# Early scatter and gather blocks, runs of four rows, a flag store in two, and half of the scattered rows added by TensorE in the second dense stage

## The chip, the cores and the metric

The kernel runs on one core of one Trainium2 chip. The metric is the device time of one execution in microseconds, the median of several runs. The kernel before takes 4722.6 us (three runs, 4721.01 to 4727.16).

## The reference, cut to what matters

Four graph layers run on 100,000 nodes of 64 features and 50,000 edges (`src`, `dst`, `edge_weight`, 32 edge features); every layer ends in a residual sum and a layer norm. Everything is float32.

```python
x = _layernorm(x + L0(x, ...))   # segment sum, max, mean of edge features by src, then a two-layer MLP
x = _layernorm(x + L1(x, ...))   # two rounds of a graph convolution by dst, two heads, mean over the heads
x = _layernorm(x + L2(x, ...))   # agg = segment_sum(vals * x[dst], src);  agg @ W.T + b
x = _layernorm(x + L3(x, ...))   # support = x @ W, normed messages from dst to src, + bias
# the second round of L1, for each head k:
#   out_k  = propagate(relu_1_k @ weight[0, k])
#   root_k = x @ root_weight[1, k]
#   out_k  = relu(out_k + root_k + bias[1, k]);   the result is the mean over the two heads
```

## The kernel before, in words

The edges are kept in two orders, by `dst` (order D) and by `src` (order S). Work on edges goes in 98 blocks (`NB`) of 512 edges (`TB = 4` tiles of `P = 128`). Work on nodes goes in 60 chunks (`CHUNKS`) of 128 x 13 nodes (`ITEMS = 13`) and a tail. A segment sum is a scan along the sorted edges on VectorE; only the last edge of every segment has its sum written to the row of its node in a table in DRAM (`m0`, `m1`, `m23`), by an indirect DMA. Rows of nodes without edges are prefilled (`fill_rows`).

The program is a row of stages, each a block of five engine programs with a barrier and a clearing of semaphores behind it (`Build.clear`, L162). In order of time: setup and the sort by `src` (`sort_phase`), `totals_phase`, `edge_mlp_phase`, `first_norm_phase`, `message_phase` "p1", `conv_phase`, `root_norm_phase` (the second dense stage), `message_phase` "p3", `norm_message_phase`, `two_norms_phase`.

An edge stage (edge MLP, p1, convolution, p3, norm message) takes its rows by indirect DMAs that GpSimd issues, four to a block of 512 edges, into a ring of four blocks; PE turns them, VectorE scans them, and ScalarE's queue stores the results in DRAM. A dense stage (first norm, root norm, two norms) scatters the stored rows: SP loads blocks into a staging ring of four (`stage_rows`, L2045), GpSimd issues four indirect DMAs to a block (`scatter_rows`, L2055) and raises `landed` for block n-2 after it has issued block n. ScalarE's queue holds each chunk's load of the table until enough blocks have landed (`hold_scattered`, L2077), by a count computed in `tables_phase` and `sort_phase`. `root_norm_phase` goes from the last node to the first (`Order.block_at`, `chunk_at`), the other two forward.

In `root_norm_phase` the order of work on an engine is written out by `chunks(eng, stage0, stage1, ...)`: step K does stage n of chunk K-n, in the order of the list. ScalarE's list is `chunks(act, load, None, pack, turned_rows, load_messages, square, deviation, store)`, so that in step K it does `load(K)`, `pack(K-2)`, `turned_rows(K-3)`, `load_messages(K-4)`, `square(K-5)`, `deviation(K-6)`, `store(K-7)`. PE's is `chunks(pe, turn, product)`: `turn(K)`, then `product(K-1)`. VectorE's is `chunks(dve, root_sum, variance, rows_out)`. `load` fetches the node rows, `pack` copies them together, `turn` transposes them on PE (L2162), `turned_rows` brings the transposed rows to SBUF (L2259), `product` multiplies them with the root weights of both heads in halves of 8 and 5 items (L2174), `load_messages` fetches the scattered rows `ms` of the chunk, 128 x 13 x 128 numbers, 832 KB (L2267), and `root_sum` adds `ms` to the products (L2189) and applies the two relus (L2191, L2195). A PE half waits until VectorE has read the same half of the chunk before (`pre_ready`).

Of the kernel before, what the change touches and what calls it, by code (L numbers as in the profile page):

```python
# [172 lines left out]
class OwnRows:  # L173


    def __init__(self, b, ctx):
        self.key = b.sb("key_own", [P, NT], I32, ctx)
        self.w = b.sb("w_own", [P, NT], F32, ctx)
        self.attr = b.sb("attr_own", [P, NT, A], F32, ctx)
        self.joined = b.sb("joined", [P, 2, QT, EROW], F32, ctx)  # L180
        self.key_in = b.sem("own_key_in")
        self.attr_in = b.sem("own_attr_in")


def setup_phase(b, g, src, dst, w, attr, own, weights):

    nc = b.nc
    with ExitStack() as c:
# [9 lines left out]
        digit_i = b.sb("digit_i", [P, NT], I32, c)  # L198
        digit_j = b.sb("digit_j", [P, 2, NT], I32, c)
# [22 lines left out]
        with nc.Block() as block:  # L222
            @block.gpsimd
            def _(pool):
# [4 lines left out]
                pool.wait_ge(made, 7)  # L229
# [9 lines left out]
                pool.wait_ge(made, 12)  # L239
# [61 lines left out]
            def _(dve):  # L301
# [9 lines left out]
                dve.wait_ge(made, 7)  # L311
                nc.vector.tensor_copy(g.iota16[:, :], iota_i[:, :])
                nc.vector.tensor_copy(g.pos[:, :], pos_i[:, :])
                dve.wait_ge(loaded, 16 * 20)
# [48 lines left out]
            def _(pe):  # L363
                pe.wait_ge(made, 12)
# [281 lines left out]
def tables_phase(b, g, o, rows, cols, kept=None):  # L646
# [5 lines left out]
    with ExitStack() as c:  # L652
# [26 lines left out]
        with nc.Block() as block:  # L679
# [19 lines left out]
            def _(dve):  # L699
# [30 lines left out]
                nc.vector.tensor_scalar(many[:, 1:2], many[:, 0:1], float(NB), None, ALU.min).then_inc(many_ready, 1)  # L730
# [31 lines left out]
def totals_phase(b, g, o, count, fills=()):  # L762
# [6 lines left out]
    with ExitStack() as c:  # L769
# [33 lines left out]
        with nc.Block() as block:  # L803
            @block.sync
# [137 lines left out]
ROW_AT, PIECES_AT, GOT_AT = 12, 42, 55  # L942
# [3 lines left out]
def edge_mlp_phase(b, g, o, rows, from_i, out, fill, od, table):  # L946
# [4 lines left out]
    with ExitStack() as c:  # L951
        got = b.sb("mlp_got", [P, 4, TB, EROW], F32, c)
# [17 lines left out]
        got_in = [b.sem(f"mlp_got_in{q}", c) for q in range(4)]  # L970
# [14 lines left out]
        with nc.Block() as block:  # L985
            @block.gpsimd
            def _(pool):
# [27 lines left out]
                for blk in range(NB):  # L1015
                    q = blk % 4
                    node_step(blk)
                    if blk >= 4:
                        pool.wait_ge(turned_ready, blk - 3)
                        pool.wait_ge(kept_ready, blk - 3)  # L1020
                    for i in range(TB):
                        at = blk * TB + i
                        nc.gpsimd.indirect_dma_start(  # L1023
                            got[:, q, i, :], None, rows[:, :], bass.IndirectOffsetOnAxis(ap=from_i[:, at:at + 1], axis=0),
                            bounds_check=limit, oob_is_err=False).then_inc(got_in[q], 16)
                pool.wait_ge(t.row_in, 16)
                pool.wait_ge(t.got_in, 16)
                for q in range(4):
                    pool.wait_ge(got_in[q], 16 * TB * quads_seen(q))

            @block.sync
            def _(sp):
# [7 lines left out]
                sp.wait_ge(t.put_ready, 1)  # L1040
                sp.dma_start(t.put_rows, t.put[:, :]).then_inc(t.put_stored, 16)
                quads(sp, (0, load))
                sp.wait_ge(t.put_stored, 16)
                sp.wait_ge(t.table_ready, 1)
                sp.dma_start(table.rearrange("(p n) c -> p n c", p=ND_P), g.fill_nd[:, :, :]).then_inc(t.stored, 16)
                sp.wait_ge(t.stored, 16)

            @block.tensor
            def _(pe):
# [6 lines left out]
                def turn_attr(blk, q, turn):  # L1056
                    s = q % 2
                    pe.wait_ge(got_in[q], 16 * TB * (turn + 1))
                    if blk >= 2:
                        pe.wait_ge(cat_ready, blk - 1)  # L1060
                    for i in range(TB):
                        ins = nc.tensor.transpose(turned[:, s, i * P:(i + 1) * P],
                                                  got[:, q, i, 0:A], g.ident[:, :])
# [40 lines left out]
            def _(act):  # L1104
                def keep(blk, q, turn):
                    at = bass.ds(blk * TB, TB)
                    act.wait_ge(got_in[q], 16 * TB * (turn + 1))
                    nc.scalar.activation(o.get[:, at], got[:, q, :, A], ACT.Copy)
                    nc.scalar.activation(o.w[:, at], got[:, q, :, A + 1], ACT.Copy).then_inc(kept_ready, 1)
# [14 lines left out]
                def mark(blk, q, turn):  # L1124
# [4 lines left out]
                    nc.scalar.activation(stage[:, s, :, D + 1], g.pos[:, at], ACT.Copy).then_inc(marked_ready, 1)  # L1129

                def store(blk, q, turn):
# [3 lines left out]
                    act.dma_start(out[bass.ds(blk * (TB * P), TB * P), :].rearrange("(i p) c -> p i c", p=P), stage[:, s]  # L1135
                                  ).then_inc(sent[s], 16)

                def fill_part(blk, q, turn):
                    fill_rows(act, fill, blk, filled)
                quads(act, (0, keep), (0, keep_most), (1, relu), (2, mark), (3, store), (3, fill_part))  # L1140
                act.wait_ge(filled, 16 * NB)
# [202 lines left out]
def sort_phase(b, g, o, from_i, fill, own, e_rows):  # L1344
# [8 lines left out]
    with ExitStack() as c:  # L1353
# [60 lines left out]
        with nc.Block() as block:  # L1414
            @block.gpsimd
            def _(pool):
# [6 lines left out]
                nc.gpsimd.iota(g.node_pos_i[:, :], [[1, wide]], base=0, channel_multiplier=wide).then_inc(node_counted, 1)  # L1423
# [15 lines left out]
            def _(act):  # L1439
# [3 lines left out]
                for q in range(4):  # L1443
                    t, to = slice(q * QT, (q + 1) * QT), own.joined[:, q % 2]
                    if q >= 2:
                        act.wait_ge(joined_out[q % 2], 16)
# [7 lines left out]
                for n, stride in enumerate([1 << k for k in range(6, -1, -1)] + [1 << k for k in range(inside - 1, -1, -1)]):  # L1454
# [6 lines left out]
                    else:  # L1461
# [3 lines left out]
                act.dma_start(o.flags[1:(NB - 1) * wide + 1].rearrange("(r n) -> r n", n=wide), same[0:NB - 1, :]  # L1465
                              ).then_inc(stored, 16)
# [3 lines left out]
                act.wait_ge(stored, 16 * 3)  # L1470
                for q in range(2):
                    act.wait_ge(joined_out[q], 16 * 2)
# [161 lines left out]
def message_phase(b, g, o, name, table, width, factor_at, weight, out, bias=None, scale_out=False, saved=None, also=None, fill=None):  # L1634
# [6 lines left out]
    with ExitStack() as c:  # L1641
# [26 lines left out]
        with nc.Block() as block:  # L1668
# [142 lines left out]
def conv_phase(b, g, o, rows, table, out):  # L1811
# [5 lines left out]
    with ExitStack() as c:  # L1817
# [37 lines left out]
        def rows_of(dram, blk):  # L1855
            return dram[bass.ds(blk * (TB * P), TB * P), :].rearrange("(i p) c -> p i c", p=P)

        with nc.Block() as block:
            @block.gpsimd
            def _(pool):  # L1860
# [11 lines left out]
                for q in range(4):  # L1872
                    pool.wait_ge(got_in[q], 16 * TB * quads_seen(q))

            @block.sync
            def _(sp):
# [15 lines left out]
                quads(sp, (0, load), (1, load_rows))  # L1892

# [151 lines left out]
def stage_rows(sp, g, o, rows, staged, staged_in, sent):  # L2045

    for n in range(NB):
        s, blk = n % RING, o.block_at(n)
        if n >= RING:
            sp.wait_ge(sent[s], 16 * TB * (n // RING))  # L2050
        sp.dma_start(staged[:, s], rows[blk * TB * P:(blk + 1) * TB * P, :].rearrange("(i p) c -> p i c", p=P)
                     ).then_inc(staged_in[s], 16)


def scatter_rows(nc, pool, o, table, staged, staged_in, sent, landed):  # L2055


    limit = pool.to_reg(N - 1)

    def wait_for(n):  # L2060
        pool.wait_ge(sent[n % RING], 16 * TB * (n // RING + 1))
        pool.sem_inc(landed, 1)  # L2062
    for n in range(NB):
        s = n % RING
        pool.wait_ge(staged_in[s], 16 * (n // RING + 1))
        for i in range(TB):
            at = o.block_at(n) * TB + i
            nc.gpsimd.indirect_dma_start(table[:, :], bass.IndirectOffsetOnAxis(ap=o.put_i[:, at:at + 1], axis=0),  # L2068
                                         staged[:, s, i, :], None, bounds_check=limit, oob_is_err=False
                                         ).then_inc(sent[s], 16)  # L2070
        if n >= 2:
            wait_for(n - 2)
    for n in range(NB - 2, NB):
        wait_for(n)
# [10 lines left out]
def root_norm_phase(b, g, o, x, rows, msgs, out):  # L2085
# [907 lines left out]
```

## Time and profile before

| what | before |
|---|---|
| median of 3 runs | 4722.6 us |
| the profiled execution | 4721.23 us, its span 4719.2 us |
| busy: PE, DVE, ACT, POOL | 2468.1, 2843.0, 871.8, 3218.5 us |
| DMA | 837.03 MB, 177 GB/s over the span; 611332 of 984375 packets under 512 B |

The span runs from the first to the last instruction that the profiler recorded, and the profiled execution's own time is 2.0 us more. Stages are told apart by the tiles that their instructions name: the edge MLP lies at 290 to 851 us, the first norm at 851 to 1402, p1 to 1931, the convolution to 2498, the root norm to 3085, p3 to 3614, the norm message to 4153 and the two norms to the end. No engine is busy for the whole span, so the page's shares don't say what a stage waits for; that has to be read stage by stage.

### The profile page before, as it was taken

Reading aid. Unit: us, or ns where it says so; the run is one execution under the profiler, and the core shown is the slowest. Engines: PE = TensorE matmul, PEld = TensorE weight load, DVE = VectorE, ACT = ScalarE, POOL = GpSimd, SP = SyncE. Lnnn points to the kernel's source line nnn. Section 1 sums busy time; section 2 is a strip of 40 time slices with the busy share of each in tenths; the row PEclk is TensorE's granted clock in tenths of the full one; section 3 lists DMA queues with packets and bytes.
Section 4 is the critical chain, followed back from the end, with each engine's and each line's share of the span. In section 5 each row is a group of like instructions: output and inputs, shape, how many; then the busy total and the mean of one; then the engine's idle time right before and its main releaser. Section 6 shows DMA issues by size and latency. Waiting matters only on the chain. (4 is left out here: it accounts for less than half of the span.)

```text
span 4719.2 us, 49161 instructions
## 1 busy us (share of the span) xinstructions
PE 2468.1 (52%) x8374; PEld 1606.5 (34%) x8374; DVE 2843.0 (60%) x5023; ACT 871.8 (18%) x2123; POOL 3218.5 (68%) x3177
## 2 busy tenths in 40 slices
PE   1148777455543333456565656645554554645554
PEld 0025455222221111244444444434443443422222
DVE  5879689344544444456567898944443665636566
ACT  1013333111110000122223333300000111112222
POOL 1047777677767777677766777467776777767775
PEclk9985555676765555677887777755555555566777
DMA  5525555566655655688887888657776899968887
GB/s 165 194 54 130 121 134 124 145 199 195 201 175 142 153 151 153 126 135 144 139 148 238 278 273 264 212 144 175 177 175 138 149 147 138 158 201 286 283 285 244
DMA packets 984375, 837.03 MB, mean 177 GB/s; under 512 B 611332, under 2 KB 777198, under 8 KB 983497
## 3 DMA queue, kind: packets, MB, share of 16 engines
q10 hardware_dynamic: 560330, 520.79, 34.8%
q0 software_dynamic: 101504, 110.91, 18.3%
q1 hardware_dynamic: 322428, 204.11, 16.3%
q8 instruction: 36, 0.59, 0.1%
q14 instruction: 77, 0.63, 0.0%
HBM read 452.12 MB, written 399.28 MB: 180 GB/s over the span
## 5 line engine op out<-in xcount | busy, mean ns | idle before, releaser
L1681 POOL DMA_INDIRECT p_got<-x,p_get x784 | 788.9, 1006 | 327.5 <-issue 218.5
L1023 POOL DMA_INDIRECT mlp_got<-e_rows,from_i x392 | 403.2, 1029 | 320.6 <-issue 316.4
L1735 PE MATMUL p_turned<-ident,p_msg 128*64 128x128 f32 x784 | 203.3, 415 | 582.9 <-DVE p_msg L1774 582.9
L2068 POOL DMA_INDIRECT m<-l_staged,S_put_i_table x392 | 405.4, 1034 | 145.3 <-issue 111.5
L2068 POOL DMA_INDIRECT m<-l_staged,D_put_i_table x392 | 400.7, 1022 | 150.5 <-issue 112.7
L1869 POOL DMA_INDIRECT conv_pair<-sums,conv_get x392 | 394.0, 1005 | 158.1 <-issue 114.3
L2068 POOL DMA_INDIRECT m<-t_staged,S_put_i_table x392 | 403.3, 1029 | 144.4 <-issue 108.5
L2493 POOL DMA_INDIRECT n_got<-sums,n_get x392 | 396.6, 1012 | 139.5 <-issue 117.0
L2174 PE MATMUL l_root_ps<-root,l_xt 128*128 128x256 f32 (+1 forms) x846 | 300.4, 523 | 209.9 <-DVE l_pre L2195 209.9
L1735 PEld LDWEIGHTS p_turned<-ident,p_msg 128*64 128x64 f32 x784 | 105.1, 158 | 630.2 <-issue 490.7
L2174 PEld LDWEIGHTS l_root_ps<-root,l_xt 128*128 128x128 f32 (+1 forms) x846 | 217.9, 272 | 296.1 <-issue 241.5
L2353 PE MATMUL l_both<-l_x,ident 128*128 128x512 f32 (+1 forms) x242 | 167.4, 786 | 266.4 <-DMA l_m<-m 238.2
L2687 PE MATMUL t_both<-t_x,ident 128*128 128x512 f32 (+1 forms) x242 | 173.3, 813 | 248.0 <-DMA t_m<-m 230.7
L2561 PE MATMUL n_res<-l3w,n_tot 64*128 64x64 f32 x784 | 189.9, 421 | 210.8 <-DVE n_tot L2611 210.8
L2561 PEld LDWEIGHTS n_res<-l3w,n_tot 64*128 64x128 f32 x784 | 174.2, 325 | 252.2 <-issue 219.2
L1706 ACT ACTIVATE p_feats<-p_got 128x256 f32<-128x256 f32 x196 | 81.6, 416 | 964.5 <-DMA p_got<-x,p_get 964.5
L1785 DVE TENSOR_TENSOR_SCAN p_tot<-p_flags,p_tot,p_turned 64x512 f32<-64x512 f32 x196 | 248.3, 1267 | 0.1
L2364 DVE TENSOR_REDUCE l_stat<-l_both 128x13 f32<-128x832 f32 (+1 forms) x61 | 61.9, 1015 | 285.2 <-PE l_both L2353 285.2
L2004 DVE SCALAR_TENSOR_TENSOR conv_stage<-conv_res,D_root_table,root_b 128x128 f32<-128x128 f32 x392 | 109.8, 343 | 181.6 <-DMA conv_rows<-conv_stage 180.6
L1083 PEld LDWEIGHTS mlp_res<-w,mlp_hid 128*128 128x128 f32 x784 | 182.2, 320 | 95.7 <-issue 95.7
L1765 DVE TENSOR_SCALAR S_end_root_table<-p_got 128x4 f32 (+1 forms) x98 | 18.4, 188 | 309.4 <-DMA p_got<-x,p_get 309.4
L1940 PE MATMUL conv_pt<-ident,conv_pair 128*128 128x128 f32 x392 | 82.1, 346 | 227.9 <-DVE conv_pair L1974 227.9
(411 smaller groups left out, 5953.8 us busy)
## 6 DMA issues: line engine op xcount, KB each, us to landing
m<-fill ACTq DMA_DIRECT2D x390, 256.0 KB
l_m<-m ACTq DMA_DIRECT2D x60, 832.0 KB
t_m<-m ACTq DMA_DIRECT2D x60, 832.0 KB
x<-l_row ACTq DMA_DIRECT2D x60, 442.0 KB
l_x<-x ACTq DMA_DIRECT2D x60, 442.0 KB
m<-fill_m SPq DMA_DIRECT2D x60, 429.0 KB
l_m<-m ACTq DMA_DIRECT2D x60, 429.0 KB
x<-l_row ACTq DMA_DIRECT2D x60, 429.0 KB
```

Source lines behind the costliest of these rows:

```text
L1023: nc.gpsimd.indirect_dma_start(got[:, q, i, :], None, rows[:, :], bass.IndirectOffsetOnAxis(ap=from_i[:, at:at + 1], axis=0), bounds_check ...
L1083: ins = nc.tensor.matmul(res[:, s, i * D:(i + 1) * D], hid[:, s, i * P:(i + 1) * P], g.w2[:, :], start=True, stop=True)
L1681: nc.gpsimd.indirect_dma_start(got[:, q, i, :], None, table[:, :], bass.IndirectOffsetOnAxis(ap=get[:, at:at + 1], axis=0), bounds_check=l ...
L1735: ins = nc.tensor.transpose(turned[:, s, i * P:(i + 1) * P], msg[:, s, i, :], g.ident[:, :])
L1785: nc.vector.tensor_tensor_scan(tot[:, s, :], flags[:, s, :], turned[:, s, :], tot[:, 1 - s, TB * P - 1:TB * P], ALU.mult, ALU.add).then_in ...
L1869: nc.gpsimd.indirect_dma_start(pair[:, q, i, 0:D], None, table[:, :], bass.IndirectOffsetOnAxis(ap=get[:, at:at + 1], axis=0), bounds_chec ...
L2068: nc.gpsimd.indirect_dma_start(table[:, :], bass.IndirectOffsetOnAxis(ap=o.put_i[:, at:at + 1], axis=0), staged[:, s, i, :], None, bounds_ ...
L2174: ins = nc.tensor.matmul(root_ps[0:p, i * 2 * D:(i + m) * 2 * D], xt[0:m * D, s % 2, i // 2 * p:(i // 2 + 1) * p], g.root1[0:m * D, 0:m * ...
L2353: ins = nc.tensor.matmul(both[0:p, s, a * D:e * D], g.ident[0:p, 0:p], part[0:p, s, a:e, 0:D], start=start, stop=not start)
L2493: nc.gpsimd.indirect_dma_start(got[:, q, i, :], None, sums[:, :], bass.IndirectOffsetOnAxis(ap=get[:, at:at + 1], axis=0), bounds_check=li ...
L2561: ins = nc.tensor.matmul(res[:, s, i * D:(i + 1) * D], tot[:, s, i * P:(i + 1) * P], weight[:, :], start=True, stop=True)
L2687: ins = nc.tensor.matmul(both[0:p, s, a * D:e * D], g.ident[0:p, 0:p], part[0:p, s, a:e, 0:D], start=start, stop=not start)
```

## The change

- **Early scatters.** The staging ring lives through the whole kernel (class `Scatter`). The edge stage ahead of each dense stage stages six blocks at the end of SP's list and issues the 16 scatters of four of them (`EARLY = 4`) at the end of GpSimd's, where it used to wait for its gathers. The dense stage goes on from the fifth. In order D the four early blocks are 88 to 85, stored some time before the end, then 97 to 89 follow (`LATE = 9`), and the counts of blocks that a chunk waits for are raised to match.
- **Early gathers.** The first three blocks of the edge MLP's gathers (`AHEAD = 3`) are issued in `totals_phase`, and the ring has eight blocks in place of four; the loops of ScalarE and SP there are written out.
- **Runs of four rows.** A block of 512 rows in DRAM is laid out `(p i)` in place of `(i p)`, so a partition's four rows lie together; `g.place` holds the new row numbers.
- **Fills moved.** The edge MLP fills both parts of `m1`; p1 and p3 fill `m23`; the norm message fills nothing.
- **Flag store in two.** The sort's store of 97 rows of flags becomes one of 96 and one of 1; the joined edge rows go out in eight pieces, not four.
- **Root norm.** `product` waits for `ms` and adds its first half (head 0) to the products with identity matmuls; VectorE adds only head 1.

```diff
@@ root_norm_phase, PE: product
                 hold(pe, xt_ready, k + 1, g.pe_tick)
+                hold(pe, m_in[s], arrived(k, s), g.pe_tick)
                 for h, (a, e) in enumerate(halves(n)):
                     if old(k, 1):
                         hold(pe, pre_ready, 2 * k - 1 + h, g.pe_tick)
...
-                                               g.root1[0:m * D, 0:m * 2 * D], start=True, stop=True)
+                                               g.root1[0:m * D, 0:m * 2 * D], start=i % 4 == 0, stop=False, skip_group_check=True)
+                    for i in range(a, e, 4):
+                        m = min(4, e - i)
+                        to = root_ps[0:p, i * 2 * D:(i + m) * 2 * D].rearrange("p (n f) -> p n f", f=2 * D)
+                        ins = nc.tensor.matmul(to[:, :, 0:D], g.ident[0:p, 0:p], ms[0:p, s, i:i + m, 0:D],
+                                               start=False, stop=True, skip_group_check=True)
@@ root_norm_phase, VectorE: root_sum
-                    nc.vector.tensor_tensor(z, z, ms[0:p, s, a:e], ALU.add).then_inc(z_ready, 1)
+                    nc.vector.tensor_tensor(z[:, :, D:2 * D], z[:, :, D:2 * D], ms[0:p, s, a:e, D:2 * D], ALU.add
+                                            ).then_inc(z_ready, 1)
@@ class Scatter
+    def begin(self, nc, pool):
+        limit = pool.to_reg(N - 1)
+        for n in range(EARLY):
+            self.scatter(nc, pool, limit, n)
+
+    def go_on(self, nc, pool):
+        limit = pool.to_reg(N - 1)
+        for n in range(EARLY, NB):
+            self.scatter(nc, pool, limit, n)
+            for k in range(n - 1) if n == EARLY else (n - 2,):
+                self.land(pool, k)
+        for n in range(NB - 2, NB):
+            self.land(pool, n)
+
+    def stage_rest(self, sp):
+        for n in range(EARLY + 2, NB):
+            self.stage(sp, n)
@@ Order.block_at
-        return NB - 1 - n if self.backward else n
+        if not self.backward:
+            return n
+        if n < EARLY:
+            return NB - 1 - LATE - n
+        return NB - 1 - (n - EARLY if n < EARLY + LATE else n)
@@ norm_message_phase (conv_phase and edge_mlp_phase alike), POOL and SP
-                for q in range(4):
-                    pool.wait_ge(got_in[q], 16 * TB * quads_seen(q))
+                early.begin(nc, pool)
...
                 quads(sp, (0, load), (2, load_flags))
+                for n in range(EARLY + 2):
+                    sp.wait_ge(sent[n % 2], 16 * (n // 2 + 1))
+                    early.stage(sp, n)
@@ totals_phase
+            if first is not None:
+                @block.gpsimd
+                def _(pool):
+                    limit = pool.to_reg(EP - 1)
+                    for blk in range(AHEAD):
+                        first.gather(nc, limit, blk)
@@ conv_phase, rows_of (the other stores and the staging loads alike)
-            return dram[bass.ds(blk * (TB * P), TB * P), :].rearrange("(i p) c -> p i c", p=P)
+            return dram[bass.ds(blk * (TB * P), TB * P), :].rearrange("(p i) c -> p i c", p=P)
@@ sort_phase, ScalarE
-                act.dma_start(o.flags[1:(NB - 1) * wide + 1].rearrange("(r n) -> r n", n=wide), same[0:NB - 1, :]
-                              ).then_inc(stored, 16)
+                for a, e in ((0, 96), (96, NB - 1)):
+                    act.dma_start(o.flags[a * wide + 1:e * wide + 1].rearrange("(r n) -> r n", n=wide), same[a:e, :]
+                                  ).then_inc(stored, 16)
```

## Rows read from the trace of the kernel before

**Rows 1.** Windows by stage: from:to us, length, each engine's busy us, PEclk, DMA.

```profile
851.00:1402.00 551.00, 283.80 (x484) 127.20 (x484) 251.69 (x305) 80.65 (x244) 405.40 (x392) 0.72 0.62 188
...
2498.00:3085.00 587.00, 357.14 (x1269) 262.48 (x1269) 511.27 (x668) 198.12 (x427) 400.73 (x392) 0.76 0.78 253
```

**Rows 2.** Waits, whole span: waiter <- releaser: us in total, times, longest.

```profile
ACT l_sq L2410 <- POOLq L2062: 413.2, 52, 39.4
...
DVE conv_stage L2004 <- DMA conv_rows<-conv_stage: 180.6, 70, 8.1
...
POOL m L2068 <- issue: 332.7, 1092, 0.3
```

**Rows 3.** Timeline of the root norm, two chunks: start, us, engine, line, what.

```profile
2699.13 0.34 ACTq L2267 DMA_DIRECT2D l_m<-m  x1
...
2705.55 1.23 DVE L2189 TENSOR_TENSOR l_root_ps<-l_root_ps,l_m 128x1024 f32<-128x1024 f32 x1 [1.11 <-DMA l_m<-m]
...
2708.00 0.34 ACTq L2267 DMA_DIRECT2D l_m<-m  x1
...
2708.39 4.93 PE L2174 MATMUL l_root_ps<-root,l_xt 128*128 128x256 f32 x14 [4.00 <-DVE l_pre L2195]
...
2713.25 0.98 PE L2162 MATMUL l_xt_ps<-ident,l_packed 128*128 128x128 f32 x7
...
2714.36 1.23 DVE L2189 TENSOR_TENSOR l_root_ps<-l_root_ps,l_m 128x1024 f32<-128x1024 f32 x1
...
2716.96 0.79 ACT L2259 ACTIVATE l_xt<-l_xt_ps 128x768 f32<-128x768 f32 x1
...
2717.35 0.34 ACTq L2267 DMA_DIRECT2D l_m<-m  x1
```

**Rows 4.** Timeline of the root norm, its start and its end.

```profile
2506.87 1.73 PE L2162 MATMUL l_xt_ps<-ident,l_packed 128*128 128x128 f32 x7 [1.15 <-ACT l_xt L2259]
...
2520.91 1.23 DVE L2189 TENSOR_TENSOR l_root_ps<-l_root_ps,l_m 128x1024 f32<-128x1024 f32 x1 [25.46 <-DMA l_m<-m]
...
2522.71 0.35 ACTq L2267 DMA_DIRECT2D l_m<-m  x1
...
2527.71 1.23 DVE L2189 TENSOR_TENSOR l_root_ps<-l_root_ps,l_m 128x1024 f32<-128x1024 f32 x1 [0.20 <-DMA l_m<-m]
...
3075.48 0.81 DVE L2189 TENSOR_TENSOR l_root_ps<-l_root_ps,l_m 32x640 f32<-32x640 f32 x1
```

**Rows 5.** Groups by line: what, xcount | busy us, mean ns | idle before.

```profile
L2174 PE MATMUL l_root_ps<-root,l_xt 128*128 128x256 f32 (+1 forms) x846 | 300.4, 523 | 209.9 <-DVE l_pre L2195 209.9
...
L2687 PE MATMUL t_both<-t_m,ident 128*128 128x512 f32 (+1 forms) x242 | 162.0, 765 | 0.0
...
L2189 DVE TENSOR_TENSOR l_root_ps<-l_root_ps,l_m 128x1024 f32<-128x1024 f32 (+1 forms) x121 | 124.0, 1024 | 57.3 <-DMA l_m<-m 56.7 <-PE l_root_ps L2174 0.2 <-issue 0.2
```

**Rows 6.** Tiles: xcount: ns min/median/max, first and last start in us.

```profile
L1023 POOL DMA_INDIRECT mlp_got<-e_rows,from_i x392: 992/997/1904, 290.9 to 829.0; - x196
...
L2068 POOL DMA_INDIRECT m<-l_staged,S_put_i_table x392: 982/982/1819, 856.2 to 1378.8; - x196
...
L1869 POOL DMA_INDIRECT conv_pair<-sums,conv_get x392: 991/997/1272, 1932.0 to 2471.0; - x196
...
L2068 POOL DMA_INDIRECT m<-t_staged,S_put_i_table x392: 977/982/1825, 4161.7 to 4683.2; - x196
```

**Rows 7.** Timeline at the ends of sort, convolution and norm message; start of p3.

```profile
262.63 0.21 DVE L1631 TENSOR_SCALAR S_blocks<-sort_many_ps 1x61 int32<-1x61 f32 x1
...
271.42 0.34 SPq L806 DMA_DIRECT2D S_tot_flags<-S_flags_dram  x1
...
2480.07 3.67 SPq L758 DMA_DIRECT2D conv_factors<-D_factors_dram  x2
...
3086.25 0.48 DVE L1754 MEMSET p_tot<- 64x512 f32 x1 [3.57 <-PEq L167]
...
4136.73 9.63 SPq L758 DMA_DIRECT2D n_flags<-S_flags_dram  x3
```

More of the change, by code:

```diff
@@ L1808, in _, with conv_phase @@
                 quads(dve, (0, messages), (1, scan), (2, finish))
-def conv_phase(b, g, o, rows, table, out):
+def conv_phase(b, g, o, rows, table, out, early):
     nc = b.nc
@@ L1892, in _ @@
                 quads(sp, (0, load), (1, load_rows))
+                for n in range(EARLY + 2):
+                    if n < EARLY:
+                        sp.wait_ge(sent[o.block_at(n) % 2], 16 * (o.block_at(n) // 2 + 1))
+                    else:
+                        for s in range(2):
+                            sp.wait_ge(sent[s], 16 * TURNS)
+                    early.stage(sp, n)
             @block.scalar
@@ L2042, in old @@
     return not isinstance(k, int) or k >= (RING if lag is None else lag)
-def stage_rows(sp, g, o, rows, staged, staged_in, sent):
-    for n in range(NB):
-        s, blk = n % RING, o.block_at(n)
-        if n >= RING:
[L2050 to L2063, printed above, removed]
+EARLY = 4
@@ new lines, with __init__, stage, scatter @@
+LATE = 9
+class Scatter:
+    def __init__(self, b, name, o, rows, table, width, ctx):
+        self.o, self.rows, self.table = o, rows, table
+        self.staged = b.sb(name + "_staged", [P, RING, TB, width], F32, ctx)
+        self.staged_in = [b.sem(f"{name}_staged_in{s}") for s in range(RING)]
+        self.sent = [b.sem(f"{name}_sent{s}") for s in range(RING)]
+        self.landed = b.sem(name + "_landed")
+    def stage(self, sp, n):
+        s, blk = n % RING, self.o.block_at(n)
+        if n >= RING:
+            sp.wait_ge(self.sent[s], 16 * TB * (n // RING))
+        sp.dma_start(self.staged[:, s], self.rows[blk * TB * P:(blk + 1) * TB * P, :].rearrange("(p i) c -> p i c", p=P)
+                     ).then_inc(self.staged_in[s], 16)
+    def scatter(self, nc, pool, limit, n):
@@ L2082, in hold_scattered, with root_norm_phase @@
     eng.sem_inc(tick, 1)
-def root_norm_phase(b, g, o, x, rows, msgs, out):
+def root_norm_phase(b, g, o, x, early, msgs, out):
     nc = b.nc
@@ L2434, in _, with norm_message_phase @@
                     act.wait_ge(stored[s], 16 * (CHUNKS // RING + (s == CHUNKS % RING)))
[L2437 removed]
+def norm_message_phase(b, g, o, rows, sums, weight, bias, out, early):
     nc = b.nc
@@ L2513, in _ @@
                 quads(sp, (0, load), (2, load_flags))
+                for n in range(EARLY + 2):
+                    sp.wait_ge(sent[n % 2], 16 * (n // 2 + 1))
+                    early.stage(sp, n)
             @block.scalar
@@ L2630, in _, with two_norms_phase @@
                 quads(dve, (3, messages), (1, add), (2, variance), (4, scan), (5, finish))
-def two_norms_phase(b, g, o, x, rows, msgs, out):
+def two_norms_phase(b, g, o, x, early, msgs, out):
     nc = b.nc
```

193 lines of the change are left out of this document (101 added, 92 removed).

## The prediction

> **What bounds the kernel now.** I read the windows by stage first, then the waits, then the timeline of the stage whose inner order the change touches, then the ends of the stages. The reader is to see two kinds of stage. Most are bounded by GpSimd, which issues 392 indirect DMAs in each: 982 ns [rows 6] and an issue gap of 0.3 us (332.7 us over 1092, [rows 2]) make a pitch of 1.29 us for scatters, 1.30 us for gathers (997 ns). In the first norm 392 scatters span 856.2 to 1378.8, 5.35 us for each block of four [rows 6], and ScalarE waits for the count of landed blocks, 413.2 us in 52 waits [rows 2]. There a scatter issued earlier moves the end of the stage.
>
> The root norm is different. Its scatters are done 60 us before it ends, and VectorE is busy 511 of 587 us [rows 1]. Sixty chunks lie between 2520.91 and 3075.48 [rows 4], 9.24 us each. VectorE's own work is some 8.8 us a chunk (2705.55 to 2714.36 without a wait, [rows 3]); the rest is waits for the load of `ms`. The timeline shows why that load is late: it is issued at 2699.13 and used at 2705.55 after a wait of 1.11 us, so it takes about 6.4 us; the next goes out at 2708.00, the next at 2717.35, 0.39 us after `turned_rows` has begun at 2716.96 [rows 3]. Each load of `ms` stands in ScalarE's list behind `turned_rows` of the chunk after it.
>
> **The root norm, the term that decides.** The new wait sits in front of `product(k)` on PE. Behind it in PE's list is `turn(k+2)`; for that waits ScalarE's `turned_rows(k+2)`; and behind this, in the same step of ScalarE's list, is `load_messages(k+1)`. So `ms` of chunk k+1 is asked for only when `ms` of chunk k has landed and PE has multiplied it. Before, `product(k)` needed only VectorE's reading of chunk k-1, so that `load_messages(k+1)` went out while chunk k was still being used, or even earlier; in [rows 3] PE multiplies at 2708.39 a chunk whose load was issued 0.39 us before. With the wait, one load is in flight at a time and nothing of the chain overlaps it. One round of the new chain:
>
> - the load of `ms`, issue to landing: 5.0 us (2522.71 to 2527.71, VectorE waiting, [rows 4]) to 6.4 us [rows 3]. With fewer loads and stores per microsecond than now I take the near end, 5.3 us;
> - `product`: 300.4 us over 60.4 chunks is 5.0 us [rows 5], about the 4.86 us from 2708.39 to the turn at 2713.25 [rows 3];
> - the identity matmuls: the trace has none here, but `two_norms_phase` sends the same 13 x 64 columns from a table of the same width through the identity: 162.0 us over 60.4 chunks, 2.7 us [rows 5];
> - `turn`: 0.98 us in [rows 3], 1.73 us at PE's half clock in [rows 4]; I take 1.3 us. PE together 9.0 us;
> - from `turn` to the next issue: 0.1 us and the 0.39 us seen between 2716.96 and 2717.35, with semaphores some 0.7 us.
>
> The sum is 5.3 + 9.0 + 0.7 = 15.0 us a chunk against 9.24. VectorE's shorter add (half of 2.05 us a chunk [rows 5], about 1.0 us saved) doesn't enter: VectorE has 7.8 us of work in 15. Nor does the rest of ScalarE's list, since VectorE's step for chunk k ends about 14 us after `ms` of chunk k landed, ahead of the next landing and of the `turned_rows` that waits for PE. Over 60 chunks that is 60 x (15.0 - 9.24) = +346 us. Bounds: PE wholly at its full clock with a load of 5.0 us gives 12.2 us a chunk, +178 us; PE wholly at its half clock gives 17.5 us, +496 us (the turn's 1.73 to 0.98 is a ratio of 1.77; with 9.0 us in the middle between the levels, 6.5 and 11.5 us). The granted clock was 0.76 in this stage and 0.72 in the first norm, whose PE also idles for each load [rows 1], which is why I stay in the middle.
>
> The Trainium skill, DMA: Bandwidth & Descriptors, Rules for kernel authors, says to issue a DMA early, compute, and wait on its semaphore late. This edit does the opposite with a wait in an in-order queue; the sum above is what that costs here.
>
> **Early blocks.** The price is POOL's time behind the last gather, and each stage has its own SP list in front of it. A barrier costs 3.57 us of idle time [rows 7].
> - Sort: 8.8 us lie between VectorE's last instruction at 262.63 and the next stage at 271.42, where a barrier alone takes 3.6 [rows 7]. The rest waits for the flag store; split into 96 rows and one I take it as hidden: -5 us (bounds 0 and -5.2).
> - Early gathers: 12 x 1.30 = -15.6 us; they fit into the totals stage, 271.4 to the first gather at 290.9 [rows 6, 7]. If VectorE bounds the edge MLP instead, 0.
> - Edge MLP into first norm: the last gather ends at 830.0 and the 17th scatter of the next stage starts at 856.2 + 21.4 = 877.6, 47.6 us later [rows 6]. After: 16 scatters (20.8 us) at once, a barrier (3.6), a small start (about 1): 25.4. That is -22 us (0 to -26). SP's loads end with the gathers there, so staging is not late.
> - Norm message into two norms: SP's last flag load ends at 4146.4 [rows 7], 10 us behind the last gather, and the staging stands behind it. Staging 2.5 us, 20.8 us of scatters, barrier and start: the 17th scatter at 4173.5 in place of 4161.7 + 21.3 = 4183.0 [rows 6]. -9.5 us (+5 to -20). Without fills this stage's gathers may also run nearer their pitch: -5 us (0 to -9).
> - Convolution into root norm: SP's last load ends at 2483.7 [rows 7]; staging and 20.8 us of scatters hold the barrier until about 2510, where the stage now ends at 2498: +11 us (0 to +14). The root norm needs six landed blocks for its first chunk, four of them early, and its first chunk starts about as far behind the barrier as now (22 us): 0. The gathers of the convolution span 1932.0 to 2471.0 [rows 6], 30 us over 392 x 1.30, and VectorE waits 180.6 us for its stores of `conv_rows` [rows 2] ahead of the work that frees the gathers' ring. Runs of 2 KB in place of 512 B should land these sooner; I take half, -15 us (0 to -30).
> - p1 and p3 keep their gathers, fills and barriers; longer store runs: -4 us together (0 to -8). The second fill in the edge MLP is hidden by its gathers, 0 (0 to +15).
>
> **The sum.** -5 - 15.6 - 22 - 9.5 - 5 + 11 - 15 - 4 = -65 us outside the root norm, +346 inside: +281. From the profiled execution's 4721.2 us this is 5002 us; the median of the runs shown is 1.4 us above that execution.
>
> **Rivals.**
> - *Half clock.* PE idles for 6 us before every burst and is granted half its clock throughout: 17.5 us a chunk, 5152 us. The granted 0.72 of the first norm, which idles 4 us in 9, speaks against all of it. The Trainium skill, TensorE: Matmul & The Clock Gate, HAM oscillation, describes just this: a wait for a DMA in every round puts the next burst back to the low clock. Here the granted clock of the stage would fall to about 0.5, with the time of this rival.
> - *Full clock and a short load.* 12.2 us a chunk, 4834 us. For it: the turn at 2713.25 in 0.98 us [rows 3], against it: the mean of 5.0 us for the product [rows 5], which also runs at a mixed clock.
> - *Faster than before.* The chain doesn't bind: if `ms` is there when PE comes to it, as it would be with two loads in flight, VectorE's saved 1.0 us counts. Now the load for the chunk after the next goes out 3.0 us after a step of VectorE has ended (2714.36 to 2717.35, [rows 3]) and takes 6.4 us; with the step of 8.8 us between, two chunks take 18.2 us, 9.1 a chunk, near the 9.24 measured. With 7.8 us in place of 8.8 it is 8.6, and 60 x 0.5 = 30 us are gained. With the -65 elsewhere: 4626 us. It decides where `load_messages(k+1)` can be issued before `ms` of chunk k has landed. The code's lists speak against it, [rows 3] too, since every load follows `turned_rows`; for it speaks only that I may misread an order. If PE's 9.0 us of work then bound the stage at 9.8 us, it would be 4690 us, also faster.
> - *The change doesn't do what it says.* The early scatters only push the barrier back, and the other gains fail: +65 us on the forecast, 5067 us.
>
> **Chances.** Forecast (14 to 16.3 us a chunk, 4940 to 5080 us) 0.60; half clock and slower 0.13; full clock and below 14 us a chunk 0.13; early blocks without gain 0.02 beyond that; faster 0.11; the gains and a small loss cancelling 0.01. A run can tell 0.2% from no change, 9.4 us. Faster 0.11, same 0.01, slower 0.88. The range 4850 to 5125 leaves out the faster case and half of the half-clock case, under 0.2.
>
> **What would show it.** In the root norm: chunks at 15 us by the starts of L2189's successor; PE idle before the product with the DMA of `ms` as releaser, about 6 us in each of 60 chunks; each load of `ms` issued about 9.7 us after the one before landed; VectorE's share down to a half; the stage near 930 us. Elsewhere: the 17th scatter 22 us nearer the last gather in the first norm, 9 us in the two norms; a first gather in the totals; the flags' barrier at 3.6 us; fewer waits on the stores of `conv_rows`. Wrong if loads of `ms` follow each other at under 11 us, or if PE waits there for something else.

## The result, and the profile after

| what | before | after |
|---|---|---|
| median of 3 runs | 4722.6 us | 4961.55 us (4961.50 to 4963.28) |
| ratio, 95% interval | | 1.0505 [1.0481, 1.0529] |
| span of the profiled execution | 4719.2 us | 4961.5 us |
| VectorE busy, whole span | 2843.0 us | 2792.3 us |
| DMA packets, of them under 512 B | 984375, 611332 | 608656, 260180 |

The kernel became 5% slower, 239 us. The first table to make from two such traces is one by stage. A stage here runs from one barrier to the next (SP's instruction of line 167 behind each stage), in microseconds:

| stage | before | after | difference | predicted |
|---|---|---|---|---|
| sort (last part, with the flag store) | 186.7 | 179.2 | -7.5 | -5 |
| totals, edge MLP, first norm | 18.6 + 560.9 + 553.5 | 20.0 + 557.1 + 523.0 | -32.9 | -37.6 |
| p1 and p3 | 526.9 + 528.5 | 524.2 + 527.0 | -4.2 | -4 |
| convolution | 567.5 | 595.4 | +27.9 | -4 |
| root norm | 587.3 | 854.6 | +267.3 | +346 |
| norm message, two norms | 542.3 + 562.4 | 559.8 + 536.0 | -8.9 | -14.5 |

Everything outside the root norm gives 25 us, the root norm takes 267. Its window, to be laid beside the second of [rows 1] (from:to us, length, busy us of PE, PE's weight loads, VectorE, ScalarE and GpSimd, granted clock, DMA share, GB/s):

```profile
2484.00:3338.00 854.00, 463.53 (x1753) 361.78 (x1753) 461.92 (x668) 205.90 (x427) 381.53 (x376) 0.74 0.53 171
```

VectorE fell from 511 to 462 us of work, as the edit meant, in a stage 267 us longer. No engine is busy for more than 55% of it and the DMA share fell too: a chain of latencies, not an engine. The waits of the stage (waiter <- releaser: us in total, times, longest) name it:

```profile
DVE l_root_ps L2259 <- PE l_root_ps L2245: 389.1, 61, 43.0
ACT l_xt L2330 <- PE l_xt_ps L2226: 377.7, 60, 11.9
PE l_root_ps L2239 <- DMA l_m<-m: 336.1, 54, 7.9
```

Read them upwards: PE waits for the load of `ms`, ScalarE waits for PE's turn, and the next load stands behind ScalarE. One round in the timeline (start, us, engine, line, what; in brackets the idle time before and its releaser):

```profile
2704.30 0.34 ACTq L2338 DMA_DIRECT2D l_m<-m  x1
2709.46 3.68 PE L2239 MATMUL l_root_ps<-root,l_xt 128*128 128x256 f32 x8 [6.32 <-DMA l_m<-m]
2712.97 1.03 PE L2245 MATMUL l_root_ps<-l_m,ident 128*128 128x256 f32 x4
2713.84 1.44 PE L2239 MATMUL l_root_ps<-root,l_xt 128*128 128x256 f32 x6
2715.21 0.87 PE L2245 MATMUL l_root_ps<-l_m,ident 128*128 128x256 f32 x4
2715.91 0.94 PE L2226 MATMUL l_xt_ps<-ident,l_packed 128*128 128x128 f32 x7
2716.97 0.96 ACT L2330 ACTIVATE l_xt<-l_xt_ps 128x768 f32<-128x768 f32 x2 [5.80 <-PE l_xt_ps L2226]
2718.08 0.34 ACTq L2338 DMA_DIRECT2D l_m<-m  x1
```

In [rows 3] PE multiplies 0.39 us after the next load has gone out. Here the load is issued at 2704.30, PE starts 5.16 us later, is through at 2716.85 (7.39 us), and ScalarE issues the next load 1.23 us after that: 13.78 us, nothing of it overlapped. VectorE's first and last add of the stage (L2259) start at 2508.3 and 3328.3, so the mean is 820.0 / 60 = 13.67 us a chunk against 9.24.

### The profile page after: what moved, and what is told of

Its sections match the earlier page's. It is cut to its first block and busy times, and to the rows that moved or that the text cites. A ratio compares the mean times of both kernels' runs of the same rounds, so it can differ in the third digit from the quotient of the medians.

```text
span 4961.5 us, 48796 instructions
## 1 busy us (share of the span) xinstructions
PE 2577.8 (52%) x8858; PEld 1711.6 (34%) x8858; DVE 2792.3 (56%) x5026; ACT 881.4 (18%) x2135; POOL 3209.3 (65%) x3178
## 2 busy tenths in 40 slices
DMA packets 608656, 837.11 MB, mean 169 GB/s; under 512 B 260180, under 2 KB 363326, under 8 KB 608281
## 3 DMA queue, kind: packets, MB, share of 16 engines
q1 hardware_dynamic: 171900, 204.11, 14.5%
## 5 line engine op out<-in xcount | busy, mean ns | idle before, releaser
L2239 PE MATMUL l_root_ps<-root,l_xt 128*128 128x256 f32 (+1 forms) x846 | 311.8, 523 | 369.7 <-DMA l_m<-m 336.1
L2259 DVE TENSOR_TENSOR l_root_ps<-l_root_ps,l_m 128x512 f32<-128x512 f32 (+1 forms) x121 | 72.3, 598 | 389.2 <-PE l_root_ps L2245 389.1
L2625 PEld LDWEIGHTS n_res<-l3w,n_tot 64*128 64x128 f32 x784 | 174.2, 325 | 267.3 <-issue 233.5
L1111 PE MATMUL mlp_hidden<-mlp_cat,w 96*128 96x512 f32 x196 | 188.4, 1064 | 34.0 <-DVE mlp_cat L1367 33.7
```

Of the source, the lines that this page charges most:

```text
L1111: nc.tensor.matmul(hidden[:, s, :], g.w1[:, :], cat[:, s, :], start=True, stop=True).then_inc(hidden_ready, 1)
L2239: ins = nc.tensor.matmul(root_ps[0:p, i * 2 * D:(i + m) * 2 * D], xt[0:m * D, s % 2, i // 2 * p:(i // 2 + 1) * p], g.root1[0:m * D, 0:m * ...
L2625: ins = nc.tensor.matmul(res[:, s, i * D:(i + 1) * D], tot[:, s, i * P:(i + 1) * P], weight[:, :], start=True, stop=True)
```

## Experiments

Each set of runs had the kernel before beside it on the same chip; its median was 4731.9, 4719.4 and 4768.0 us in the three sets. Ratios are to that. "us a chunk" is the distance between the first and the last add of VectorE on `root_ps`, over 60.

### What of the root norm's loss is the wait, what the matmuls

```diff
 e1: product of the changed kernel, put back as before
-                    hold(pe, m_in[s], arrived(k, s), g.pe_tick)
...
-                            ins = nc.tensor.matmul(to[:, :, 0:D], g.ident[0:p, 0:p], ms[0:p, s, i:i + m, 0:D],
...
+                        nc.vector.tensor_tensor(z, z, ms[0:p, s, a:e], ALU.add).then_inc(z_ready, 1)
 e2: the same, but the hold stays
```

> The changed kernel with its root norm as before: no wait for ms ahead of the product on PE, no identity matmuls, VectorE adds all 128 columns. Chain theory (the new wait leaves one load of ms in flight): the root norm falls back from 854 us (13.6 us a chunk) to about 587 us, so 4961 - 267 = 4694 us, 27 us under the kernel before, which is what the early blocks bring outside. Rival (the longer time has another source as well, such as the early scatters ahead of the root norm or the longer store runs): the root norm stays over 620 us and the time over 4722.

Measured: 4689.8 us, ratio 0.9906 [0.9876, 0.9937]; the root norm 573.7 us, 9.08 us a chunk. The expected time held; against the kernel before of its own set it is 42 us under, where I had 27. The root norm is even 14 us shorter than before the change: its first chunk starts 18.1 us behind the barrier where it was 22.2, and the pace is 9.08 against 9.24 us a chunk. So the rest of the change, taken together, doesn't make the kernel slower. One stage of it does get longer, the convolution: 599.6 us here, 567.5 before.

> The changed kernel with the wait for ms ahead of the product, but without the identity matmuls; VectorE adds all 128 columns. Chain theory: load 4.9 us, product and turn 5.5 us, ScalarE 1.1 us, so 11.5 us a chunk against 13.6: 60 x 2.1 = 126 us under the changed kernel, 4835 us, and still some 110 us over the kernel before. Rival (PE's added work is the price, the wait costs nothing): 9.2 us a chunk, 4694 us.

Measured: 4905.7 us, ratio 1.0362 [1.0320, 1.0404]; the root norm 789.7 us, 12.61 us a chunk. The rival is gone: the wait alone costs 789.7 - 573.7 = 216 us, and the identity matmuls with the shorter add another 854.6 - 789.7 = 65. But my 11.5 us a chunk was too short by 1.1, and 4835 us by 71. The timeline of this run shows where most of it lies:

```profile
3101.99 0.34 ACTq L2332 DMA_DIRECT2D l_m<-m  x1
3106.96 6.14 PE L2239 MATMUL l_root_ps<-root,l_xt 128*128 128x256 f32 x14 [6.13 <-DMA l_m<-m]
3113.03 0.98 PE L2226 MATMUL l_xt_ps<-ident,l_packed 128*128 128x128 f32 x7
3115.25 0.34 ACTq L2332 DMA_DIRECT2D l_m<-m  x1
...
3119.97 4.82 PE L2239 MATMUL l_root_ps<-root,l_xt 128*128 128x256 f32 x14 [5.95 <-DMA l_m<-m]
```

The product of 14 matmuls takes 6.14 or 4.82 us here. In the changed kernel (the round shown above) its first eight take 3.68 us, 460 ns each, and the last six 1.44, 240 ns each. The granted clock was 0.50 from 2706.2 to 2712.8 and 1.00 from 2713.0 to 2719.7: PE comes out of a wait of 6 us at the low level (1.2 GHz) and rises within the burst, so that the identity matmuls and the turn are done at the high one (2.4 GHz).

My 5.5 us for product and turn was what is left of the 7.39 us of that round without the 1.90 of the rows of the identity matmuls. Two things were wrong with it. These rows overlap their neighbours: from start to start the identity matmuls hold the chain for 0.87 + 0.70 = 1.57 us. And the rest doesn't run as before: with less work on PE the granted clock of the stage is 0.67 against 0.74, and the same 846 matmuls of the product are busy for 333.5 us in the page of e2 and 311.8 in that of the changed kernel, 0.36 us a chunk. Together this is 0.7 of the 1.1 us.

### Can the wait be kept and its price dropped?

```diff
 e3: ScalarE's list in the root norm of the changed kernel
-                chunks(act, load, None, pack, turned_rows, load_messages, square, deviation, store)
+                chunks(act, load, None, pack, load_messages, turned_rows, square, deviation, store)
 e4: the same list in e1 (no wait, no identity matmuls)
```

> The changed kernel with one edit: in ScalarE's list of the root norm the load of ms stands ahead of the turned rows and is taken one step earlier against them, so that it no longer waits for PE's turn of the chunk after it. Wait and identity matmuls stay. Chain theory: two or more loads are in flight, the chunk falls to the longer of VectorE's 7.6 us and PE's 7.7 us of work plus gaps, 8.3 to 9.0 us; with 8.7 the root norm takes 560 us and the kernel 4665 us, under both kernels. Rival (PE's added work or its lower clock bounds the stage, whatever the order of the loads): 9.8 us a chunk or more, 4730 us or more.

Measured: 4687.0 us, ratio 0.9908 [0.9873, 0.9944]; the root norm 574.3 us, 8.95 us a chunk. Exchanging two names in a list takes 280 us off the root norm with the wait and all of PE's added work still in place: what cost was the place of the load in ScalarE's queue. As a name's place in the list also says which chunk it works on, step K now does `load_messages(K-3)` and `turned_rows(K-4)`; what the order within a step and what the earlier chunk gives, no run parts. The rival (PE's work bounds it at 9.8 or more) fell. The size was off by 22 us: I had expected 8.7 us a chunk and 4665.

> The load of ms ahead of the turned rows as in the run before, but with the product as in the kernel before: no wait, no identity matmuls, VectorE adds all 128 columns. It tells what the half add on PE is worth once the loads are early. Chain theory: VectorE's 8.5 to 8.8 us a chunk bound it, 8.9 us with gaps, 4675 us; 5 to 30 us over the run with the identity matmuls. Rival (the half add brings nothing, the loads alone do): no difference to that run.

Measured: 4688.7 us, ratio 0.9912 [0.9885, 0.9939]; 8.97 us a chunk. Here the rival held: the half add on PE is worth nothing in this order. Something bounds both runs alike, and the waits of e3's root norm say what:

```profile
PE l_xt_ps L2226 <- ACT l_xt L2330: 154.9, 46, 14.4
...
DVE l_root_ps L2259 <- PE l_root_ps L2245: 113.7, 28, 47.2
```

PE idles for ScalarE's `turned_rows`, which in a step stands behind the load of `x`, `pack` and the load of `ms`; VectorE then idles for PE (47.2 us of its 113.7 lie ahead of the first chunk). That led to the next edit, `turned_rows` first in each step:

```diff
 e5: e3, and in chunks() an order of the stages within a step
+    order = list(first) + [n for n in range(len(stages)) if n not in first]
...
+                chunks(act, load, None, pack, load_messages, turned_rows, square, deviation, store, first=(4,))
 e6: the same order in e4 (no wait, no identity matmuls)
```

> The run with the loads of ms ahead (wait and identity matmuls kept), and in each step of ScalarE's list of the root norm the turned rows stand first, ahead of the next load of x, the packing and the load of ms. There the trace had PE idle 137 us for the turned rows (L2330), which stood behind ScalarE's store and packing, and VectorE 67 us for the product. Theory (ScalarE's order is the bound once the loads are early): the chunk falls from 8.9 us to 7.9 to 8.4 us, the root norm by 30 to 45 us (its last scatters land at about 2985 and end it near 3010), the kernel to about 4650 us. Rival (VectorE and its waits for ScalarE within a chunk are the bound): 8.9 us as now, 4687 us.

Measured: 4629.7 us, ratio 0.9817 [0.9782, 0.9852]; the root norm 521.1 us, 8.12 us a chunk. The root norm is 53 us shorter than e3's, where I had expected 30 to 45. The two kernels ran in different sets: e3 lies 45 us under the kernel before of its set, e5 90 under that of its own. VectorE now runs from one chunk into the next: 7.76 us between two of its last products, the first add 0.94 us behind the last product of the chunk before, with no wait in brackets:

```profile
2705.90 1.03 DVE L2300 TENSOR_TENSOR l_row<-l_cen,l_stat 128x832 f32<-128x832 f32 x1
2706.84 0.69 DVE L2261 TENSOR_TENSOR l_root_ps<-l_root_ps,l_m 128x512 f32<-128x512 f32 x1
...
2713.66 1.02 DVE L2300 TENSOR_TENSOR l_row<-l_cen,l_stat 128x832 f32<-128x832 f32 x1
```

The end of the stage doesn't run so. ScalarE's queue holds the load of `ms` for the last full chunk until its scatters have landed (waiter <- releaser: us in total, times, longest; line 2126 raises `landed`):

```profile
ACT l_row L2347 <- POOLq L2126: 23.3, 10, 17.6
```

For most of the stage the adds of one chunk and the next start 7.8 to 7.9 us apart, and at this wait 20.7. So in this order the scatters, at GpSimd's pitch, end the stage, where in e3 no two chunks were more than 11.5 us apart.

> The same order of ScalarE's list, with the product of the kernel before: no wait, no identity matmuls, VectorE adds all 128 columns. It tells what the half add on PE is worth. Theory: VectorE's 8.5 us of work a chunk and short waits bound it, 8.8 us a chunk, 4680 us, 30 us over the run with the half add on PE. Rival (the half add is worth nothing in any order): no difference between the two.

Measured: 4659.6 us, ratio 0.9880 [0.9846, 0.9914]; the root norm 548.0 us, 8.65 us a chunk. As expected, 30 us over e5: once VectorE is the bound for most of the stage, what PE takes off it counts. Here no chunk takes over 8.8 us, not even at the end, so the 30 us are what the half add brings after e5's wait for the last scatters has eaten a part. The windows of the root norm in e5 and, in the second fence, e6 (columns as above):

```profile
2481.00:3001.00 520.00, 383.94 (x1753) 311.23 (x1753) 456.06 (x668) 203.45 (x427) 377.17 (x376) 0.87 0.84 281
```

```profile
2482.00:3030.00 548.00, 341.47 (x1269) 267.43 (x1269) 507.82 (x668) 203.86 (x427) 387.64 (x376) 0.77 0.79 267
```

VectorE is busy 456 of 520 and 508 of 548 us, and PE's granted clock is 0.87 with the added matmuls against 0.77 without: the same matmuls of e5 took 464 us of PE in the changed kernel and take 384 here.

### What the early blocks bring

```diff
 e7: e5 with
-EARLY = 4
+EARLY = 1
-SLOTS, AHEAD = 8, 3
+SLOTS, AHEAD = 8, 0
```

> The run with the turned rows first, but only one block of scatters issued early in each of the three stages instead of four, and no block of gathers in the totals stage. By the trace of the changed kernel, POOL's drain at the end of a stage ends 8 to 9 us after its last scatter, where a barrier without it takes under 4. Theory: the gathers cost 13 us when moved back; in the first norm and the two norms 12 scatters (15.4 us) move behind the barrier, of which the barrier that comes 4 to 11 us earlier gives back a part, so 5 to 11 us each; the root norm starts 10 us earlier. Together +15 to +25 us over the run with four blocks. Rival (early scatters bring nothing, as each only pushes the barrier back): +13 us from the gathers, less 10 from the root norm: 0 to +5 us.

Measured: 4652.1 us, ratio 0.9858 [0.9824, 0.9893], 22 us over e5 (31 between the profiled executions). The sum is within the 15 to 25 us expected, its parts are not. By stage against e5: totals, edge MLP and first norm +30.7 us (14.7 of it up to the last gather), convolution and root norm +4.1 (-11.3 and +15.4), norm message and two norms -2.4 (-15.2 and +12.8). So four early blocks instead of one pay in one place of three. The reason is the end of the stage. In the changed kernel's convolution the sixteenth early scatter and the next one are

```profile
2474.33 0.98 POOL L2118 DMA_INDIRECT m<-l_staged,D_put_i_table  x1 [0.31 <-issue]
2484.81 0.97 POOL L2118 DMA_INDIRECT m<-l_staged,D_put_i_table  x1 [9.50 <-POOLq L167]
```

9.5 us apart, where I had counted a barrier of 3.57 [rows 7]. What holds is GpSimd's own DRAIN at the end of its block; the last of the other engines, SP, has its own at 2468.3. The rows in the convolution of the changed kernel (duration in ns, start in us):

```profile
L1897 POOLq DRAIN  x1: 23282/23282/23282, 2459.9 to 2459.9; - x1
...
L1897 SPq DRAIN  x1: 127/127/127, 2468.3 to 2468.3; - x1
```

GpSimd's ends at 2483.2, 7.9 us after the last scatter (2475.3); in the norm message it takes 23.3 us as well and ends at 4424.7, 7.9 us after the last one there (4416.8). In e7, with four scatters, it takes 12.1 us and ends 6.9 us after the last. Before the change the DRAIN took 6.6 us in the convolution, behind the waits for the landed gathers and hidden by the stage's last block. With one block in e7 the 17th scatter starts 48.6 us behind the last gather in the convolution, with four in e5 48.0 us: the twelve scatters moved ahead of the barrier (15.4 us) push it back by as much, since SP can stage them only after its last flag load and the last stores. In the edge MLP staging starts with the last gather, and the same two distances are 43.4 and 32.7 us. Gathers behave otherwise: behind the twelve early gathers of the totals stage the DRAIN ends 2.0 us after the last one (280.7 to 282.7 in the changed kernel).

### Runs of four rows

```diff
 e8: e5 with every
-.rearrange("(p i) c -> p i c", p=P)
+.rearrange("(i p) c -> p i c", p=P)
 and g.pos in place of g.place, node_pos_i as before
```

> The run with the turned rows first, with each stage's rows stored and staged in single rows (128 to 512 bytes) as in the kernel before, in place of runs of four rows. Theory (the stages with gathers go by GpSimd's pitch, and VectorE's waits for its stores are slack): within 5 us of that run in all, the convolution's gathers at 540 to 547 us either way. Rival (the longer runs land sooner and let the gathers go on, as the prediction had it): the convolution 15 us longer than with runs of four, 20 to 25 us in all.

Measured: 4618.9 us, ratio 0.9792 [0.9759, 0.9826], convolution 586.9 us against e5's 588.1. The rival fell: longer runs bring nothing. But the medians lay 11 us apart on the side of single rows, with intervals that overlap; both were run again, together with the root norm alone:

```diff
 e9: the kernel before, with the root norm of e5 and nothing else
 e10: e5 again
 e11: e8 again
```

> The kernel before with the root norm of the run with the turned rows first (wait, identity matmuls, loads of ms early, turned rows first) and nothing else of the change: no early blocks, single rows, flags in one store. It parts the root norm's gain from the rest. Theory (both add up, and in the root norm the scatters are now the bound: 392 at 1.29 us plus some 45 us around them): the root norm 545 to 550 us in place of 587, the kernel 38 to 42 us under the kernel before; the early blocks and the flags then make the other 50 to 60 us of the 90 that the run with all of it gained. Rival (without early scatters the faster chain only waits for them): 10 us or less under the kernel before.

> The run with the turned rows first once more, for the comparison with single rows on one chip. Long-run rival: at or under the time with single rows. Theory by the profiles so far (convolution gathers 540 to 550 us in eight profiles with runs of four rows, 539.0 and 538.4 in the two with single rows): some 5 to 10 us over it; about 90 us under the kernel before.

> The same with single rows in the stores and the staging, once more. If the 11 us between the medians were chance, the two are within 5 us of each other; if the longer runs cost, this one is again 7 to 14 us faster, and the convolution's gathers are at 538 to 540 us.

Measured: e9 4727.1 us, 0.9917 [0.9899, 0.9936]; e10 4649.5 us, 0.9760 [0.9741, 0.9779]; e11 4648.7 us, 0.9756 [0.9736, 0.9776]. e9's root norm takes 547.9 us, 39 under the 587.3 of before, and the kernel is 41 us faster: the expected sum. The rest of the change is then worth 78 us in this set, more than the 50 to 60 expected. By stage, e10 against e9: sort -7.6 us, totals to first norm -30.6, convolution +12.2, root norm -24.6, norm message and two norms -32.5. In the last, 20.6 us are the norm message's gathers: 537.0 us in e9, 516.4 in e10. The eleven profiles without fills in that stage have 514.5 to 516.8, the kernel before 518.9; whether the fills or the set made 537.0 is open. In the root norm the wait for the last scatters is 42.1 us in e9 and 21.5 in e10: with the fast chain the early scatters do move the end of this stage, by about what they add to the convolution. e10 and e11 are equal, so the 11 us didn't come again, nor did my 5 to 10 us for the longer runs show. What is left is the first norm, shorter with single rows both times (522.0 against 526.5 us, 521.2 against 528.2); two pairs of profiles don't settle it, and the totals of the second pair don't show it. The convolution's gathers took 557.2 and 560.8 us here and 565.5 in e9, whose convolution is that of the kernel before, against 538 to 550 in the profiles of the other sets. The same kernel had 540.1 as e5 and 557.2 as e10: that stage varies between sets by more than anything the layout did to it. Why stayed open; the record has the number 3 for the chip of both sets, so it doesn't show that the chip is the cause.

e5 is the version to keep: 1.8% and 2.4% less than the kernel before in its two sets, and by the ratios 6.5% less than the changed kernel (0.9817 / 1.0505 = 0.935).

## Why the prediction was right, and where it was not

- **The term that decides held in its mechanism.** One load of `ms` in flight, PE waiting for it, each load issued after the turn of the chunk after: the trace after shows it, e2 has the loss with the wait alone, and e3 keeps the wait and loses nothing. The Trainium skill, DMA: Bandwidth & Descriptors, Rules for kernel authors, has it as issuing early and waiting late; e3 waits at the same place as the changed kernel, asks for the load earlier in ScalarE's list, and is 280 us shorter in this stage.
- **Its size was 1.3 us a chunk too long (15.0 against 13.67, 80 us over 60 chunks).** PE's part was 7.39 in the round shown where I had 9.0. The product was about right (5.0; 3.68 + 1.44 = 5.1). The identity matmuls came to 1.9 us where I had 2.7, taken from a row at a mixed clock, and the turn to 0.94 where I had 1.3; both run at the end of the burst, at the high level. The rest, 0.6 us, is overlap: the three rows add up to 7.96, and I had added durations. ScalarE's part was 1.2 us, not 0.7. The load was about right (5.3; 5.16 in this round, 4.97 and 4.72 in those of e2). VectorE's and ScalarE's own work stayed out of the chain, as worked out.
- **The half-clock rival fell.** The granted clock of the stage stayed at 0.74; its bursts start at the low level and leave it after the first eight matmuls or so. The Trainium skill, TensorE: Matmul & The Clock Gate, HAM oscillation, has the work behind a wait for a DMA start at the low clock. The trace agrees (460 ns a matmul behind a wait of 6.32 us). That the whole burst would stay there was the rival's own step, and it is what fell: 240 ns later in the burst.
- **Early blocks: predicted -65 us outside the root norm, measured -25.** The rival that early scatters only push the barrier back held in two places of three (e7). The flag store gave 7.5 us (5): between VectorE's last instruction at 263.33 and the next stage at 264.38 lies 1.1 us, less than the 3.6 I took for any barrier. Around the first norm it was 33 of 37.6: the last gather comes 13.1 us sooner behind the sort's end (15.6), and the first norm ends 19.8 us sooner behind that gather (22), though GpSimd's DRAIN stood in the way there too (the gap ahead of its 17th scatter is 11.1 us).
- **The convolution is the step that failed in sign.** I had -15 us for its gathers, from VectorE's 180.6 us of waits for stores [rows 2]. The page after has them as long as before:

```profile
L2049 DVE SCALAR_TENSOR_TENSOR conv_stage<-conv_res,D_root_table,root_b 128x128 f32<-128x128 f32 x392 | 109.8, 343 | 189.9 <-DMA conv_rows<-conv_stage 182.7
```

  They are slack beside gathers that GpSimd issues at its own pitch, and e8, e10 and e11 show that the layout moves nothing. The mistake was to take the longest wait of an engine that doesn't bound the stage for a price. The gathers took 7.6 us more, less than the 17 us between e5 and e10, which are one kernel. The end of the stage, from the last gather to the barrier, grew by 20.3 us (27.7 to 48.0) where I had 11: 5.9 of the rest is the DRAIN (9.5 against 3.6), and the first staged block was there 5.5 us after its issue (2449.5 to 2455.0), not 2.5.
- **The two norms** and the stage ahead gained 9 of 14.5 us. The first scatter came where I had it, 13.4 us behind the last gather; the 5.9 us of DRAIN are what is missing.
- **The rival "faster than before"** was put down to loads issued before `ms` of the chunk before has landed, worth 30 us through VectorE's saved 1.0 us. e3 to e6 show that this isn't enough: it needed `turned_rows` first as well, and then the half add is worth just 30 us (e5 against e6).

The two errors ran against each other, 80 us too much inside the root norm and 40 us too much gain outside, so 5002 us lies only 40 over the measured time. That the total came so near is luck; the mechanism of the root norm isn't.

## What to carry to other kernels

A wait added in one in-order queue is priced by following who waits for that queue, down to the next load: here PE's wait reached ScalarE's queue and left one transfer in flight. Before moving work to another engine, see that its input is asked for a full step ahead; the same work was worth -65 us with the load late, 0 with the load early, and +30 with the order around it right. Scatters issued just ahead of a stage's end bring GpSimd's DRAIN onto the path; here they paid only where their input was ready by the last gather. Before taking a mean duration out of a burst, look at what its rows overlap, and expect the rest of the burst to run at another granted clock.

## What the runs showed of the hardware

- GpSimd's DRAIN ends 6.3 to 9.5 us after the last early scatter in every run that has them (7.9 in each convolution and norm message with 16 of them), but 2.0 us after the last of twelve early gathers. Where all had landed before (end of the first norm, `landed` raised at 1342.7) it still took 5.28 us. What it waits for in that case the traces don't show.
- In the changed kernel a burst of fp32 matmuls behind a wait of 6 us runs at 460 ns for a 128x256 product, at a granted clock of 0.50, and then at 240 ns, at 1.00. In e2, with fewer matmuls in the burst, one product of 14 takes 6.14 us at a granted clock of 0.51, low throughout.
- The same 1753 matmuls of the root norm had a granted clock of 0.74 in 854 us (changed kernel), 0.82 in 574 (e3) and 0.87 in 520 (e5), and PE was busy with them for 464, 400 and 384 us.
- The same convolution took 540.1 and 557.2 us for its 392 gathers in two sets of runs of one kernel (e5, e10), and 538.4 and 560.8 in those of another (e8, e11).
